# Layer 2's node lookups of k: one float32 matmul against three bfloat16 ones

## The diff under test

The one-hots of layer 2 become bfloat16, in half the room. When the dense stage of layer 2 comes to its product 14, VectorE splits the 125x75 float32 values of k in three bfloat16 parts, each the rounded rest of those before it (`part_k`, five small operations, as layer 1 has it). Each lookup is then three bfloat16 matmuls of 75 columns that accumulate in the same place of PSUM, instead of one float32 matmul of 75 columns. The selection behind it stays as it was.

```diff
--- before.py
+++ after.py
@@ -261,6 +261,11 @@
         weights_room = wE.rearrange("p a b -> p (a b)")
 
         THIRD = -(-KCOLS * HM // 2)
+        hots2_end = ALPHA_AT + RL + HOTS[1] // 2
+        THIRD2 = -(-KCOLS // 2)
+        thirds2 = [big[0:TN, hots2_end + i * THIRD2:hots2_end + (i + 1) * THIRD2].bitcast(BF16)[:, 0:KCOLS] for i in range(3)]
+        k_rest2 = big[0:TN, hots2_end + 3 * THIRD2:hots2_end + 3 * THIRD2 + KCOLS]
+        assert hots2_end + 3 * THIRD2 + KCOLS <= ALPHA_AT + RL + HOTS[1]
         thirds = [weights_room[0:TN, 6 * FOUND[0] + i * THIRD:6 * FOUND[0] + (i + 1) * THIRD].bitcast(BF16)[:, 0:KCOLS * HM] for i in range(3)]
         k_rest = weights_room[0:TN, 6 * FOUND[0] + 3 * THIRD:6 * FOUND[0] + 3 * THIRD + KCOLS * HM]
         assert 6 * FOUND[0] + 3 * THIRD + KCOLS * HM <= STEPS * HM
@@ -276,8 +281,7 @@
                 places_at = [AMAX_AT + RL + PICKED[1], K_AT + STEPS + 6 * FOUND[1]]
                 assert hots_at + HOTS[1] <= AMAX_AT and places_at[0] + PLACES[1] <= K_AT and places_at[1] + PLACES[1] <= MASKS_AT
             return ([big[:, at:at + PLACES[l]].bitcast(BF16) for at in places_at],
-                    (big[0:TN, hots_at:hots_at + HOTS[l] // 2].bitcast(BF16) if l == 0 else big[0:TN, hots_at:hots_at + HOTS[l]]
-                     ).rearrange("p (k q e) -> p k q e", k=2, q=PER[l]),
+                    big[0:TN, hots_at:hots_at + HOTS[l] // 2].bitcast(BF16).rearrange("p (k q e) -> p k q e", k=2, q=PER[l]),
                     big[:, picked_at:picked_at + PICKED[l]].rearrange("p (k x) -> p k x", k=2),
                     [sel_in[:, sel_at + i * FOUND[l]:sel_at + (i + 1) * FOUND[l]] for i in range(6)])
 
@@ -937,8 +941,10 @@
                         pe.wait_ge(s["places_hot"], BEFORE[l] + g + 1)
                         pe.wait_ge(s["k_taken"], BEFORE[l] + g + (1 if l == 1 else 2))
                     if l == 1:
-                        last = pe.matmul(bank[6 + k][:, m * KCOLS:(m + 1) * KCOLS], place_hots[:, k, m, :],
-                                         qk_node[0:TN, :, R:2 * R], start=True, stop=True)
+                        pe.wait_ge(k_parted, 2)
+                        for i, third in enumerate(thirds2):
+                            last = pe.matmul(bank[6 + k][:, m * KCOLS:(m + 1) * KCOLS], place_hots[:, k, m, :], third,
+                                             start=(i == 0), stop=(i == 2))
                     else:
                         pe.wait_ge(k_parted, 1)
                         for i, third in enumerate(thirds):
@@ -1699,14 +1705,18 @@
 
                 def part_k():
 
-                    dve.wait_ge(s["qk_copied"], 2 + WT + NT)
+                    dve.wait_ge(s["qk_copied"], 2 + (WT if l == 0 else 0) + NT)
+                    parts, rest = (thirds, k_rest) if l == 0 else (thirds2, k_rest2)
                     node = lambda ap: ap.rearrange("p (r t h) -> p r t h", t=NT, r=R)
                     table = qk_node[0:TN, :, R * H:2 * R * H].rearrange("p t (r h) -> p r t h", r=R)
-                    link(nc.vector.tensor_copy(node(thirds[0]), table))
-                    link(nc.vector.tensor_tensor(node(k_rest), table, node(thirds[0]), ALU.subtract))
-                    link(nc.vector.tensor_copy(thirds[1], k_rest))
-                    link(nc.vector.tensor_tensor(k_rest, k_rest, thirds[1], ALU.subtract))
-                    nc.vector.tensor_copy(thirds[2], k_rest).then_inc(k_parted, 1)
+                    if l == 1:
+                        node = lambda ap: ap.rearrange("p (t r) -> p t r", t=NT)
+                        table = qk_node[0:TN, :, R:2 * R]
+                    link(nc.vector.tensor_copy(node(parts[0]), table))
+                    link(nc.vector.tensor_tensor(node(rest), table, node(parts[0]), ALU.subtract))
+                    link(nc.vector.tensor_copy(parts[1], rest))
+                    link(nc.vector.tensor_tensor(rest, rest, parts[1], ALU.subtract))
+                    nc.vector.tensor_copy(parts[2], rest).then_inc(k_parted, 1)
 
                 def q_ends():
 
@@ -1974,6 +1984,7 @@
                         q_of_edges()
                     if l == 1 and j == PLACES_FROM:
                         found_tiles()
+                        part_k()
                     g, m = divmod(j - LEFTS * LOOK_FROM[l], LEFTS)
                     if -l < g + 1 < GROUPS[l] and m == 3:
                         place_hot(g + 1)
```

## The computation

```python
def rgat_conv(x, W, q, k, b, src, dst, etype, heads, out_ch, n_nodes):
    xr = jnp.einsum('nd,rdf->rnf', x, W)
    oi = xr[etype, dst]
    oj = xr[etype, src]
    qi = oi @ q
    kj = oj @ k
    alpha = jax.nn.leaky_relu(qi + kj, NEG_SLOPE)
    m = jax.ops.segment_max(alpha, dst, num_segments=n_nodes)
    e = jnp.exp(alpha - m[dst])
    z = jax.ops.segment_sum(e, dst, num_segments=n_nodes)
    a = e / (z[dst] + EPS)
    msg = (a[:, :, None] * oj.reshape(-1, heads, out_ch)).reshape(-1, heads * out_ch)
    return jax.ops.segment_sum(msg, dst, num_segments=n_nodes) + b

h = jax.nn.elu(rgat_conv(x, W1, q1, k1, b1, src, dst, edge_type, 4, 192, n))
out = rgat_conv(h, W2, q2, k2, b2, src, dst, edge_type, 1, 768, n)
x = _layernorm(x + out)
```

## Where the time went without the edit

| what | value |
|---|---|
| time, median of 3 runs | 2834.3 us (2832.58 to 2848.54) |
| the profiled execution | 2838.9 us, span 2837.3 us |
| PE (matmul) busy | 2545.5 us, 90% |
| PEld (weight load) busy | 1647.7 us, 58% |
| VectorE busy | 1370.5 us, 48% |
| ScalarE busy | 1023.4 us, 36% |
| GpSimd busy | 1621.9 us, 57% |
| mean granted clock of TensorE | 0.97 |
| the chain that ended last | PE 83%, issue 9%, DVE 4% |

### Profiler output for the unedited kernel

How to read it: one execution, slowest core, us unless ns; L and a number is a source line. 1 busy time by engine, 2 the same in 40 slices (tenths; PEclk the granted TensorE clock), 3 DMA queues, 4 the chain that set the end, 5 groups by cost and what they waited for, 6 DMA issues and landing times.

```text
span 2837.3 us, 42537 instructions
## 1 busy us (share of the span) xinstructions
PE 2545.5 (90%) x10251; PEld 1647.7 (58%) x10251; DVE 1370.5 (48%) x2676; ACT 1023.4 (36%) x2950; POOL 1621.9 (57%) x1672
## 2 busy tenths in 40 slices
PE   8988788887989899899998999999998989999998
PEld 4545444444568888888886655565554444444444
DVE  7435444444477777777779543332332222222122
ACT  0100000000048777787877300000002445444544
POOL 1477555555446566565663666666623666666664
PEclk9989899999999999999999999999999999999999
DMA  8542233322258888888884223232226988988986
GB/s 286 162 113 53 67 82 79 83 71 54 62 177 266 259 264 262 258 269 262 263 252 136 66 77 89 73 85 61 77 66 184 308 284 293 296 288 292 295 285 220
DMA packets 163569, 505.16 MB, mean 178 GB/s; under 512 B 54505, under 2 KB 60178, under 8 KB 163349
## 3 DMA queue, kind: packets, MB, share of 16 engines
q0 software_dynamic: 96048, 354.41, 40.6%
q1 hardware_dynamic: 57719, 143.22, 15.6%
q10 hardware_dynamic: 9692, 6.10, 1.0%
HBM read 424.00 MB, written 79.54 MB: 177 GB/s over the span
## 4 chain that ended last, share of the span: by engine, by line
PE 83%; issue 9%; DVE 4%; another core or an unknown queue 2%; DMA 1%; ACT 0%; DVEq 0%; POOL 0%; ACTq 0%; SPq 0%; POOLq 0%
PE banks L1039 29%; PE banks L1081 21%; PE banks L1101 11%; PE banks L1105 11%; PE banks L922 5%; PE banks L947 1%; PE banks L782 1%; PE banks L747 1%; DVE big L2040 1%; PE banks L940 1%; PE banks L740 1%; PE banks L758 1%; DVE ring L1570 1%; DVE ring L1885 1%
## 5 line engine op out<-in xcount | busy, mean ns | idle before, releaser
L1528 POOL DMA_INDIRECT ring<-xr_table,row_idx x704 | 670.3, 952 | 462.1 <-issue 156.3
L1503 POOL DMA_INDIRECT big<-k_table,row_idx x700 | 690.6, 987 | 418.9 <-issue 202.5
L1304 ACT ACTIVATE work<-work,wE 128x125 f32<-128x125 f32 x1760 | 552.8, 388 | 154.1 <-PE banks L1081 117.8
L1081 PE MATMUL banks<-ring,work 128*125 128x193 f32 x2816 | 510.5, 334 | 63.9 <-issue 31.5
L1039 PE MATMUL banks<-work 128*125 128x384 f32 x1548 | 538.7, 489 | 5.3 <-issue 4.7
L1081 PEld LDWEIGHTS banks<-ring,work 128*125 128x125 f32 x2816 | 457.2, 188 | 112.9 <-issue 84.5
L2040 DVE TENSOR_TENSOR big<-big,banks 125x772 f32 x440 | 421.7, 958 | 173.0 <-PE banks L1081 152.1
L1885 DVE TENSOR_TENSOR ring<-ring,banks 125x384 f32<-125x384 f32 x330 | 177.9, 552 | 632.0 <-PE banks L1039 381.8
L1039 PE MATMUL banks<-big,work 128*125 128x384 f32 x1152 | 426.6, 515 | 18.9 <-DVE ring L1885 10.8
L1039 PEld LDWEIGHTS banks<-work 128*125 128x125 f32 x1548 | 283.0, 188 | 189.1 <-issue 12.0
L1326 ACT ACTIVATE work<-rel,wE 128x125 f32<-128x125 f32 x440 | 213.3, 485 | 318.1 <-PE banks L1105 250.2
(11 more groups left out here) (297 smaller groups left out, 1912.2 us busy)
## 6 DMA issues: line engine op xcount, KB each, us to landing
xr_table<-ring SPq DMA_DIRECT2D x75, 337.8 KB
xr_table<-ring SPq DMA_DIRECT2D x75, 336.9 KB
work<-in_L_gnn_W SPq DMA_DIRECT2D x36, 384.0 KB, 11.9
ring<-xr_table,row_idx POOLq DMA_INDIRECT x704
big<-k_table,row_idx POOLq DMA_INDIRECT x700
work<-in_x_turned SPq DMA_DIRECT2D x25, 375.0 KB, 17.7
out<-work SPq DMA_DIRECT2D x25, 336.0 KB
work<-in_x SPq DMA_DIRECT2D x23, 336.0 KB
```

The costliest lines, as they stand in the source:

```text
L1081: last = pe.matmul(bank[2 * slot + half][0:TN, m * HW:(m + 1) * HW], one_hots[l][:, slot, h, :], row[:, half * HB2 + m * HW:half * HB2 + ( ...
L1304: last = nc.scalar.activation(one_hots[l][:, slot, h, :], hot[:, slot, :], ACT.Copy, scale=wE[:, bass.ds(st, 1), h:h + 1].rearrange("p a b ...
L1503: nc.gpsimd.indirect_dma_start(k_at(l, st), None, ktab[l], bass.IndirectOffsetOnAxis(ap=row_idx[:, st:st + 1], axis=0)).then_inc(s["k_gath ...
L1528: nc.gpsimd.indirect_dma_start(row_slot(l, st % GS), None, xrtab[l], bass.IndirectOffsetOnAxis(ap=row_idx[:, st:st + 1], axis=0)).then_inc ...
```

## Forecast, written ahead of the run

TensorE was taken to bound layer 2's dense stage; lookups, likely +2 us, and the split, at most about 1 us, summed to +2 to +3 us: 2836.5 us predicted, range 2828 to 2846, within 1% at 0.95.

## Timing with the edit

Run time went up by 0.9%.

The changed kernel took 2866.58 us (median of 11 runs, 2854.88 to 2884.39), the kernel before 2840.85 us in the same comparison (11 runs, 2823.95 to 2855.58). The ratio is 1.009, 95% interval 1.0062 to 1.0119: slower by 0.9%, some 26 us. The profiled execution of the changed kernel had a span of 2874.1 us against 2837.3 us.

A forecast was written before the change was run, and what follows sets the result against it.

The forecast's parts named there:

- TensorE bounds the stage, and GpSimd's gathers are paced by it: Layer 2's dense stage: TensorE sets its time; gathers wait 51.9 us for products, so time added to TensorE's stream reaches the end.
- The few us of idle time in the stretch: Layer 2's dense stage: its products stood idle for only a few us in 295, taken as showing that TensorE bounds it.
- a lookup cost about 0.18 us and would cost 0.17 to 0.23 us: Layer 2's 108 lookups on TensorE: 19 us before; the change in all -1 to +5 us, likely +2.
- Layer 1's six wider bfloat16 matmuls: Layer 1: six matmuls of 200 and 100 columns, with loads, took 0.40 us, 67 ns each; parts priced at 55 to 67 ns.
- The sum, "+2 to +3 us": Whole kernel: lookups likely +2 us, the split's five small operations at most about 1 us; no measurable difference.
- three bare loads of 0.1 us, or a late split: Layer 2's lookups: loads bare one behind another cost some 14 us, with a late split 2850 us; slower by over 1% 0.03.
- VectorE gains nothing from the narrower one-hots: Layer 2's one-hots on VectorE: no gain that could be counted; 768 columns took 625 ns, and VectorE isn't the bound.

## Looking back

### Why the prediction was wrong

**The main cause.** The kernel got 26 us slower (ratio 1.009) because TensorE stood still more often while GpSimd issued its gathers of k (indirect DMAs, 16 to a burst), and not because of the work in the lookups. A stall here is time by which two of its matmuls start further apart than at full rate, nearly always with no wait that the profile shows. In the stretch of the dense stage that holds layer 2's 108 lookups, TensorE got through some 140 to 160 loads and matmuls at its full rate from the start of a burst, and then only about one matmul in 0.7 us or more, until some 3 us after the burst. A burst of 16 gathers lasts 20 us. The float32 kernel reached that point as the burst ended (8 of 11 bursts, 9.8 us of stalls); the changed one, with six loads and matmuls to a lookup for four, reached it at 17 to 20 us in all 11 bursts (34.8 us of stalls). That the length of the burst decides is shown by changing it alone in the changed kernel: with bursts of 8, 16 and 32 gathers the lookups' stretch had 10.8, 34.8 and 128.0 us of stalls, and the kernel took 0.9963, 1.009 and 1.0654 of the time before. What holds TensorE up is not shown (see below).

**That TensorE bounds the stage, and GpSimd's gathers are paced by it: right, and not enough.** The prediction took "bounded by TensorE" to mean bounded by the time of its matmuls, and asked only what the gathers wait for, not what they do to TensorE. The few us of idle time in the stretch were read as noise that stays. They were the tip of a limit: in 8 of 11 bursts one began 20 to 22 us after the burst had begun.

**That a lookup cost about 0.18 us and would cost 0.17 to 0.23 us: right at the low end, even too dear.** A product with its lookup has a period of 2.12 us where it was 2.15 us, so 108 lookups save 3 to 4 us of the array's time. Layer 1's six wider bfloat16 matmuls had given an upper bound of 67 ns for a part with its load. By the periods (2.12 us against 1.93 to 1.97 us without a lookup) three parts cost 0.15 to 0.19 us, 50 to 63 ns each.

**The sum, "+2 to +3 us": the step that failed.** It held the lookups and the split, and no term for TensorE being held up beside the gathers, nor for its clock. In the profiled executions the stretch grew by 32 us: 25 us of stalls (9.8 to 34.8), some 7 us from matmuls at the low clock (29 pairs of matmuls 0.60 to 0.66 us apart instead of 0.32, against 6 pairs), and 3 to 4 us back from the lookups; some 3 to 4 us stay unaccounted. The clock is a consequence: in the kernel with bursts of 32 it was 1.00 while TensorE was busy, 0.67 and 0.50 in the 20 us in which it nearly stood still, and 1.00 again after. This is what the Trainium skill describes under "HAM oscillation — how this bites in real kernels" in "TensorE: Matmul & The Clock Gate", that waits which idle TensorE bring its clock down; the trace agrees, with 34.1 us at 1.2 GHz where there had been 3.4.

**That a slower outcome would come from three bare loads of 0.1 us, or a late split: wrong.** Neither is there. The five operations of the split took 1.3 us on VectorE and were done 7.7 us ahead of the first lookup. A difference within 1% was given 0.95, and the measured 0.9% just falls in it, by luck, since its cause was not in the sum; the range, to 2846 us, was far too narrow.

**That VectorE gains nothing from the narrower one-hots: wrong, without effect on the time.** One took 429 ns where it had taken 625 ns, 3.5 us less over 18 of them, on an engine that doesn't bound the stage.

**The other explanation, the wait that each lookup now carries, is ruled out.** Waiting once instead of 108 times left the changed kernel at 2865.5 us (ratio 1.0107); adding such waits to the float32 kernel left it at 2835.52 us (1.001). With the third part left out, so that a lookup has four loads and matmuls again, the kernel took 2836.64 us (1.0027, 1.0001 to 1.0054) with 18.9 us of stalls. So the two instructions more carry most of the loss. The stalls that remain above the 9.8 us fit the shorter lookup, with which TensorE gets through the same number sooner; no run tests that by itself.

**What the change costs without long bursts.** With bursts of 8 the float32 kernel took 0.9932 and the changed one 0.9963 of the time before, a difference of 0.3% with intervals that overlap, and the stretch 268.6 and 278.0 us, again with more stalls in the second (10.8 against 2.9 us, nearly all where bursts ran together). In none of these did the saving of 3 to 4 us in the array show in the time.

**What stays open.** How GpSimd's gathers hold TensorE up was not tested. Two readings fit the runs. TensorE's next instructions may come too slowly, which was the guess behind the runs. Or what its finished instructions leave behind is taken away too slowly, until it can't go on. The traces hold a sign for the second. When a product is done, ScalarE or VectorE takes it out of PSUM on TensorE's signal. In the changed kernel, a product that ended 12.2 us into the burst that began at 1747.3 was copied 10.6 us after its end, though TensorE went on at its full rate until 1765.8; one that ended 4.0 us into the next burst was copied at once (each product, then its copy):

```profile
1757.35 2.17 PE L1045 MATMUL banks<-work 128*125 128x384 f32 x6
1770.11 0.48 ACT L1289 COPY ring<-banks 125x384 f32<-125x384 f32 x1 [13.70 <-remote]
...
1777.06 2.17 PE L1045 MATMUL banks<-work 128*125 128x384 f32 x6
1779.32 0.48 ACT L1289 COPY ring<-banks 125x384 f32<-125x384 f32 x1 [3.76 <-PE banks L1045]
```

The store that had to free the copy's room had landed at 1746.5. The other copies in the stretch show the same. Of products that ended in the first 8 us of a burst, all 11 in either kernel were copied 0.09 us after their end. Of those that ended 12 to 17 us into a burst, 11 were copied 1.6 to 8.4 us after their end in the kernel before, and 10 were copied 4.9 to 10.6 us after it in the changed one. So signals between the engines come late in a burst before TensorE stalls at 17 to 22 us, and a change to the kernel that tells the two readings apart was not run. Nor is the number of loads and matmuls fixed, as 116 and 122 in the burst behind the last lookup show.

Fetches of instructions from memory go on during bursts (queue q8, blocks of 16 KB about every 35 us in both kernels) and the stalls don't follow them. The Trainium skill's page "Runtime: NRT & Kernel Launch", section "Instruction fetch mechanics", states the block of 16 KiB, and the trace agrees; it also calls the fetch hidden behind the issue of instructions, and no run here separates the fetch from what comes behind it.

### What to carry to other kernels

Before trading one long instruction for several short ones on the engine that sets the time, count instructions per us as well as their durations, and look at what the "issue" gaps already there line up with: here a few us in 279 marked a limit that 11% more loads and matmuls walked into. Look also at how long after a product the engine that takes it over starts: a lag that grows over a burst came here before the stalls did. Where GpSimd issues gathers beside a dense stream of matmuls, keep its bursts short: 8 at a time with a pause after each took 0.7% off the float32 kernel (ratio 0.9932, 0.99 to 0.9964), and 32 at a time made the changed one 6.5% slower than the kernel before, at about the same mean pace.

### What was not expected of the hardware

While GpSimd issued indirect DMAs back to back, one each 1.25 us, TensorE kept its full rate for 17 to 22 us, 138 to 164 loads and matmuls, and then dropped to one matmul in 0.7 to 3.5 us, though the profile shows no wait in most of these gaps, and in the burst of 32 that is shown above DMA moved under 20 GB/s. ScalarE's copies of finished products came late before that, 1.6 to 10.6 us after products that ended 12 to 17 us into a burst of 16, and up to 28.9 us with bursts of 32, against 0.09 us in the first 8 us of a burst. The last such gap ended some 3 us after most bursts of 16, and 5 to 11 us after those of 32, and a pause of about 2 us between bursts of 8 was enough for the next 8. The same is seen in the unchanged layer 1, where matmuls lost 93.9 us to stalls from 240 to 800 us in the kernel before, 79.9 us of them within 8 us of the last gather of a burst; what of that is the gathers' doing was not tried.
